# Batch 0 first: loads, layer-norm root and constants reordered at the start of a six-block decoder kernel

## The chip, the cores and the metric

The kernel runs on one core of one Trainium2 chip. The metric is the device time of one launch in microseconds (us); of the three runs shown the median is the time. TensorE is called PE, VectorE DVE, ScalarE ACT, GpSimd POOL and SyncE SP. SP and ACT each have a queue of DMAs that they issue, and issuing takes their time.

## The reference

Two decoder layers on x of shape (8, 256, 256): eight batches of 256 tokens with 256 features. `_layernorm` has no weights.

```python
x = x + _L0_attn_ref(_layernorm(x), Wq, bq, Wk, bk, Wv, bv, Wd, bd)   # 16 heads of 16, band |i-j| <= 64
x = x + _L0_xattn_ref(_layernorm(x), ctx, ctx, mask, ...)             # cross attention, key mask
x = x + _L0_ffn_ref(_layernorm(x), router_w, w1, w2, bias)            # 8 experts, top 2, capacity
x = x + _L1_attn_ref(_layernorm(x), ...)                              # neural memory, chunks of 64
x = x + _L1_xattn_ref(ctx, ctx, _layernorm(x), ...)                   # cross attention, no mask
x = x + _L1_ffn_ref(_layernorm(x), ...)                               # 8 routed experts and a shared one
```

## The kernel before

x stays in SBUF for the whole run as `X`, 128 partitions by 16 tiles of 128 tokens (two tiles, `TJ`, to a batch). Six stages update it in place. Stages 0 and 1 (self and cross attention of layer 0) run as one stream of 16 batch passes, g = 0 to 15, written by `attention_pe`, `attention_act`, `attention_dve`, `attention_pool` and `attention_sync` with `first` = 0; stage 4 (cross attention of layer 1) is a second stream of 8 passes, g = 16 to 23, by the same functions with `first` = 2. The expert layer (stage 2) and the memory layer (stage 3) stand between the two streams, the routed layer (stage 5) comes last.

The order within a stream is written by hand in slots. A pass has 16 slots, one for each head, and every function walks `slots(first)` from -26 on; `due(first, s, offset)` says that pass g does a step in slot 16 g + offset. So the passes overlap: while pass g attends, pass g+1 is normalised, transposed and projected. A step is in program order on its engine, behind all that stands in earlier slots.

One pass, with its offsets: DVE normalises the two token tiles into `xn` (-25); PE transposes them (-23); ACT copies the result to `xnT` (-22); PE projects queries and keys (-20, -19) and values (-12); ACT adds the bias and scale and makes `qT` and `kT` (-19, -18). Scores need more than bf16: each of q and k is split into three bf16 parts (`q_part`, `k_part`), by a cast on ACT, a difference on POOL (q, `query_rest`) or DVE (k, `key_rest`), a second cast on ACT, and a second difference. The parts are then stacked by DMA, six copies of q and six of k for each half f of the heads, 16 partitions each, into `qS` and `kS` in the arena; `stack` on SP issues all of them one by one (L537). PE takes the scores of a head from the stacks (-10 + head, `scores`, L636), DVE takes the row maximum (`row_max`, L426), `shift_parts` (L436, L438) splits the maxima, PE turns them, ACT copies them and sends them by DMA as two more rows of `qS`, and from slot 0 on PE computes the transposed scores with the shift (`scores_across`, L653), ACT the exponentials (L835), POOL adds halves (L510), PE attends and DVE divides. The two rows of `kS` against the shift are ones, set once to a stream by a POOL memset. POOL's `add_bias` (L495, offset -24) adds the output bias `bo` to X ahead of the residual.

Layer norm needs a reciprocal root of the variance. `norm_dve` and `norm_act` make it for all 16 tiles at once with ACT's Sqrt, a DVE reciprocal and one Newton step. Stages whose input is finished batch by batch use `moments` and `group_root` instead: 13 small DVE instructions (four on one operand and a constant, then three Newton steps of three), each waiting for the one ahead, on a group of batches, `GROUPS`.

Ahead of the first stream stands a prologue. SP loads all of x in one DMA (L1866), four weights of stage 0 (L1873), eight raw weights of the two cross attentions (L1871), and 16 small weights of later stages (L1874 to L1892). ACT issues 18 bias loads and the key mask (L1959 to L1964), waits for all the biases and scales the three bq. POOL fills the identity, the band, the cleared buffers, ones and routing constants (L1908 to L1943). DVE takes the statistics of all 16 tiles (L1981), makes the bf16 identity, constants of the memory stage and the key mask, permutes the columns of Wq and Wk (L1841) and folds bv Wd into the output bias (L1850, L1855) with two PE matmuls (`spread_bias`, L1861) between. PE waits for all that it will ever need of it before its first instruction:

```python
pe.wait_ge(s_w, 16 * 4)
pe.wait_ge(s_idb, 2)
pe.wait_ge(s_mask, 2)
pe.wait_ge(s_perm, 2)
pe.wait_ge(s_va1, 4)
pe.wait_ge(s_one, 1)
spread_bias(pe, 0, oT[:, 0], bank[5])
```

Of the kernel before, what the change touches and what calls it, by code (L numbers as in the profile page):

```python
# [19 lines left out]
P = 128  # L20
# [19 lines left out]
def decoder_kernel(nc, A, out):  # L40
    ctx = ExitStack()
    with ctx:
# [80 lines left out]
        def got(b, c):  # L123
# [80 lines left out]
        s_id, s_const, s_mask = sem("identity_ready"), sem("constants_ready"), sem("mask_ready")  # L204
        s_wt, s_wtc, s_perm = sem("weight_transposed"), sem("weight_copied"), sem("columns_permuted")
        s_va1, s_bq, s_clr = sem("ones_ready"), sem("bq_scaled"), sem("buffers_cleared")
# [17 lines left out]
        s_km, s_idb = sem("key_mask_loaded"), sem("bf16_constants_ready")  # L224
# [16 lines left out]
        s_mp, s_mpc, s_mf, s_mz = (sem(n) for n in (  # L241
            "w1_transposed", "w1T_ready", "gains_folded", "memory_zeroed"))
# [16 lines left out]
        NB = 18  # L259
# [3 lines left out]
        ROOT = {0: 0, 2: 1, 4: 2, 5: 3}  # L263
# [79 lines left out]
        GROUPS = ((0, B // 2), (B // 2, B))  # L343
# [24 lines left out]
        def attention_dve(dve, first):  # L368
            norm_dve(dve, NORM[first])
# [86 lines left out]

            for s in slots(first):
# [21 lines left out]
                for u in range(len(GROUPS)):  # L479
# [3 lines left out]
                    for part in range(3):  # L483
                        if due(first, s, 25 + part) == done_at:
                            group_root(u, part)

        def attention_pool(pool, first):
# [24 lines left out]
            for s in slots(first):  # L512
                if 0 <= s < H * STREAM[first]:
                    add_halves(base + s // H, s % H)
                if (g := due(first, s, -24)) is not None:
                    add_bias(g)
                if (g := due(first, s, -18)) is not None:
                    query_rest(g, 0)
                if (g := due(first, s, -16)) is not None:
                    query_rest(g, 1)  # L520

        def attention_sync(sp, first):
# [16 lines left out]
            def clear_rows(c):  # L539
# [4 lines left out]
                sp.dma_start(out_rows.rearrange("(h p q) d -> h p q d", h=16, p=P)[c], zeros[:, :, 0:D]).then_inc(s_oz, 16)  # L544

            if first:
                load_context(B * first)
            for s in slots(first):
# [19 lines left out]
        def attention_pe(pe, first):  # L568
# [29 lines left out]
            def project_q(g):  # L598
                L = g // B
                if g == B:  # L600
# [39 lines left out]
            def scores_across(g, i):  # L640

                cols, maskT = width(g), (band, kmaskT, None)[g // B]
                if i % 4 == 0:
                    pe.wait_ge(s_shd, 16 * (HEADS * g + i // 4 + 1))
                if g == B and i == 0:
# [84 lines left out]
            def turn_mask(g):  # L730

                pe.wait_ge(s_kc, DH * (g + 3))
                for k in range(TJ):
# [5 lines left out]
            for s in slots(first):  # L739
# [21 lines left out]
                if (g := due(first, s, -19)) is not None:  # L761
                    project_k(g)
                if (g := due(first, s, -1)) is not None:
# [11 lines left out]

        def attention_act(act, first):
            base = B * first
# [69 lines left out]
            norm_act(act, NORM[first], ACT.Exp)  # L847
# [1197 lines left out]
```

## Time and profile before

| | us |
|---|---|
| median of three runs | 1864.15 (1862.57 to 1867.26) |
| the profiled execution | 1866.19 |
| its span | 1864.5 |
| PE busy | 1604.8 (86% of the span) |
| DVE, ACT, POOL busy | 970.5, 695.0, 561.5 |

The span runs from the first to the last instruction of the profile; 1.7 us of the profiled execution lie around it. A line of the timeline gives start, duration, engine, source line, what it writes and reads, and in brackets how long its engine was idle ahead of it and for whom. `SPq` and `ACTq` are the issuing of DMAs on SP and ACT.

### The profile page before, as it was taken

Reading aid. Unit: us, or ns where it says so; the run is one execution under the profiler, and the core shown is the slowest. Engines: PE = TensorE matmul, PEld = TensorE weight load, DVE = VectorE, ACT = ScalarE, POOL = GpSimd, SP = SyncE. Lnnn points to the kernel's source line nnn. Section 1 sums busy time; section 2 is a strip of 40 time slices with the busy share of each in tenths; the row PEclk is TensorE's granted clock in tenths of the full one; section 3 lists DMA queues with packets and bytes.
Section 4 is the critical chain, followed back from the end, with each engine's and each line's share of the span. In section 5 each row is a group of like instructions: output and inputs, shape, how many; then the busy total and the mean of one; then the engine's idle time right before and its main releaser. Section 6 shows DMA issues by size and latency. Waiting matters only on the chain.

```text
span 1864.5 us, 31457 instructions
## 1 busy us (share of the span) xinstructions
PE 1604.8 (86%) x10409; PEld 1231.3 (66%) x10409; DVE 970.5 (52%) x3149; ACT 695.0 (37%) x1671; POOL 561.5 (30%) x782
## 2 busy tenths in 40 slices
PE   2798999999726999959999999999995688885999
PEld 1566666565424666648889899899884455544888
DVE  3588889888441000136544435444443488865444
ACT  2455554555311211213334334343341356553322
POOL 4466565565251110121012011120101356552000
PEclk9799999999857999979999999999996799995999
DMA  5334342223111332340000000000002222210000
GB/s 142 87 111 115 88 112 71 69 65 111 39 67 41 128 102 100 121 144 1 1 1 1 2 1 1 2 1 1 1 1 63 73 68 68 69 36 0 12 17 17
DMA packets 140167, 100.16 MB, mean 54 GB/s; under 512 B 21862, under 2 KB 133539, under 8 KB 139760
## 3 DMA queue, kind: packets, MB, share of 16 engines
q1 hardware_dynamic: 132736, 89.94, 17.0%
q0 software_dynamic: 3072, 7.45, 1.1%
q8 instruction: 82, 1.34, 0.3%
q10 hardware_dynamic: 4208, 0.86, 0.3%
q14 instruction: 69, 0.57, 0.1%
HBM read 42.11 MB, written 18.91 MB: 33 GB/s over the span
## 4 chain that ended last, share of the span: by engine, by line
PE 69%; DVE 10%; issue 7%; ACT 4%; POOL 3%; SPq 3%; DMA 2%; ACTq 1%; DVEq 0%; POOLq 0%
PE bank L1122 6%; PE bank L1134 6%; PE bank L1472 4%; PE bank L594 4%; PE bank L1774 3%; PE bank L1784 3%; PE bank L1535 3%; PE bank L696 3%; PE bank L1567 3%; PE bank L636 3%; PE bank L715 2%; SPq L537 2%; PE bank L1510 2%; DVE inverse L444 2%; PE bank L653 2%
## 5 line engine op out<-in xcount | busy, mean ns | idle before, releaser
L510 POOL TENSOR_TENSOR psums<-arena 128x256 f32<-128x256 f32 x384 | 283.5, 746 | 266.2 <-ACT arena L835 260.2
L835 ACT ACTIVATE arena<-bank 128x512 f32<-128x512 f32 (+1 forms) x384 | 211.7, 562 | 282.4 <-PE bank L653 254.4
L1424 POOL TENSOR_TENSOR arena<-arena,ones 128x256 f32<-128x256 f32 x64 | 46.5, 727 | 461.5 <-ACT arena L1657 461.4
L636 PE MATMUL bank<-arena 96*128 96x256 bf16 (+1 forms) x768 | 145.0, 272 | 42.8 <-DMA arena<-q_part 24.3
L653 PE MATMUL bank<-arena 98*128 98x256 bf16 (+1 forms) x768 | 141.4, 265 | 0.9 <-ACT arena L835 0.5
L636 PEld LDWEIGHTS bank<-arena 96*128 96x128 bf16 x768 | 56.2, 99 | 119.0 <-issue 28.9
L1472 PE MATMUL bank<-ctxs,arena 128*128 128x256 f32 (+1 forms) x512 | 120.6, 360 | 0.0
L1122 PE MATMUL bank<-oT,arena 128*128 128x512 f32 x256 | 113.8, 603 | 1.0 <-ACT oT L1152 1.0
L1134 PE MATMUL bank<-arena 128*128 128x256 f32 x512 | 112.6, 380 | 0.7 <-ACT arena L1159 0.7
L426 DVE CUSTOM_DVE_ANT_0 masked<-bank,kmask 128x256 bf16<-128x256 f32 x256 | 95.6, 418 | 26.9 <-PE bank L636 26.4
L1134 PEld LDWEIGHTS bank<-arena 128*128 128x128 f32 x512 | 96.6, 190 | 15.0 <-ACT arena L1159 1.5
L1282 DVE TENSOR_TENSOR arena<-bank,C 128x192 f32<-128x192 f32 x128 | 45.5, 355 | 116.4 <-PE bank L1498 113.6
L423 DVE TENSOR_REDUCE row_top<-bank 128x2 f32<-128x512 f32 x128 | 85.3, 683 | 38.1 <-PE bank L636 36.7
L1159 ACT ACTIVATE arena<-bank 128x512 f32<-128x512 f32 x64 | 38.2, 598 | 173.2 <-PE bank L1122 173.2
L426 DVE CUSTOM_DVE_ANT_0 masked<-bank,band 128x192 bf16<-128x192 f32 x256 | 78.9, 351 | 39.3 <-PE bank L636 38.1
L696 PE MATMUL bank<-arena,va 128*32 128x256 f32 (+1 forms) x1536 | 97.5, 372 | 1.4 <-ACT arena L835 1.4
L653 PEld LDWEIGHTS bank<-arena 98*128 98x128 bf16 x768 | 75.1, 99 | 33.8 <-ACT arena L835 2.6
L1472 PEld LDWEIGHTS bank<-ctxs,arena 128*128 128x128 f32 x512 | 90.7, 194 | 7.3 <-issue 0.2
L1084 POOL DMA_INDIRECT out_rows<-arena,target x32 | 31.2, 975 | 211.7 <-DVE arena L1055 206.8
L444 DVE RECIPROCAL inverse<-bank 128x256 f32<-128x256 f32 x48 | 84.0, 1750 | 17.7 <-PE bank L701 17.7
L1739 DVE SCALAR_TENSOR_TENSOR X<-bank,cf,X 128x256 f32 (+1 forms) x128 | 56.1, 479 | 65.0 <-PE bank L1784 65.0
L1122 PEld LDWEIGHTS bank<-oT,arena 128*128 128x128 f32 x256 | 49.5, 194 | 60.8 <-issue 59.0
(322 smaller groups left out, 3554.2 us busy)
## 6 DMA issues: line engine op xcount, KB each, us to landing
arena<-k_part SPq DMA_DIRECT2D x288, 64.0 KB, 2.4
arena<-q_part SPq DMA_DIRECT2D x288, 64.0 KB, 2.4
arena<-in_L_ffn_w SPq DMA_DIRECT2D x16, 1024.0 KB, 8.0
xe_rows<-arena SPq DMA_DIRECT2D x16, 257.0 KB, 3.6
arena<-xe_rows SPq DMA_DIRECT2D x16, 257.0 KB, 8.7
out_rows<-arena SPq DMA_DIRECT2D x16, 256.0 KB, 3.3
ctxs<-in_ctx SPq DMA_DIRECT2D x16, 256.0 KB, 3.4
X<-in_x SPq DMA_DIRECT2D x1, 2048.0 KB, 9.9
```

Source lines behind the costliest of these rows:

```text
L423: nc.vector.reduce_max(row_top[:, i, :], src[:, 0:TJ * cols].rearrange("p (j k) -> p j k", j=TJ), AX.X).then_inc(s_mx, 1)
L426: last = nc.vector.tensor_tensor_reduce(masked[:, i % 2, j, 0:cols], src[:, j * cols:(j + 1) * cols], mask[:, j, 0:cols], 1.0, -3.0e38, AL ...
L444: nc.vector.reciprocal(inverse[:], bank[4 + f][:, S:2 * S]).then_inc(s_rc, 1)
L510: nc.gpsimd.tensor_tensor(psums[:, i % 8, :], probsT[:, i % 8, 0, :], probsT[:, i % 8, 1, :], ALU.add).then_inc(s_ps, 1)
L594: last = nc.tensor.matmul(to[:, m * S:(m + 1) * S], w[:, k, m * P:(m + 1) * P], x_[:, k, :], start=k == 0, stop=k == DH - 1)
L636: last = nc.tensor.matmul(bank[i % 2][:, j * cols:(j + 1) * cols], qS[0:STACK, g % 2, head_of(i), j * P:(j + 1) * P], kS[0:STACK, g % 2, h ...
L653: last = nc.tensor.matmul(to[:, k * cols:(k + 1) * cols], kS[0:SHIFTED, g % 2, head_of(i), k * P:(k + 1) * P], qS[0:SHIFTED, g % 2, head_o ...
L696: nc.tensor.matmul(bank[4 + f][32 * c:32 * c + 32, span(cols, k)], va[:, g % 2, k, 4 * f + c, HD * s:HD * s + 32], probsT[:, (4 * r + c) % ...
L835: nc.scalar.activation(to, frm, ACT.Exp).then_inc(s_ex, 1)
L1122: last = nc.tensor.matmul(bank[2 + f % 2][:], w1[:, r, k, f * P:(f + 1) * P], xeT[:, k, :], start=k == 0, stop=k == DH - 1)
L1134: last = nc.tensor.matmul(bank[4 + c // 2][:, (c % 2) * D:(c % 2 + 1) * D], hT[:, f, c * P:(c + 1) * P], w2[:, r, f, :], start=f == 0, sto ...
L1472: last = nc.tensor.matmul(to[:, 0:cols], w[:, k, :], x_[:, k, S - cols:S], start=k == 0, stop=k == DH - 1)
```

## The change

SP loads x in two pieces: batch 0 ahead of the weights of stage 0, batches 1 to 7 behind them. The 16 small loads leave the prologue and go out one to three at a time in slots 16 g + 11 (`load_small`). ACT issues only the biases of stage 0 first, waits for these six, scales one bq and touches Exp; the other biases and the key mask (13 DMA issues) go out in slot -10, and their scaling follows in slot 20. DVE takes the statistics of batch 0 alone and roots them with `group_root` on a new group (0, 1); the permuted weights, the bf16 identity, the folded bias, the other 14 tiles' statistics and their root (group (1, 8)) stand in slots -24 to -13, the key mask in slot 8 and the memory constants in slot 24. PE has no prologue left; its waits stand at the instructions that need them, and `spread_bias` in slot -18. For pass 0 ACT issues the q parts 1 and 2 of the stack (`stack_queries`, six DMAs), and `stack` on SP takes q ahead of k everywhere. `add_bias` moves from offset -24 to -13. The memset of the two rows of ones is written as fp32 over the same bytes, half as many elements, and for the second stream it stands in slot -15, behind the first two `query_rest`, with PE's wait for it at the first `scores_across`. Several semaphores are merged.

```diff
-        GROUPS = ((0, B // 2), (B // 2, B))
+        GROUPS = ((0, 1), (1, B), (0, B // 2), (B // 2, B))
+        ROOTS = {0: (2, 3), 2: ()}
...
         def attention_dve(dve, first):
-            norm_dve(dve, NORM[first])
+            if first:
+                norm_dve(dve, NORM[first])
...
+            if not first:
+                dve.wait_ge(s_x, 16)
+                first_stats(0, TJ)
+                moments(0, 0)
+                for part in range(3):
+                    group_root(0, part)
             for s in slots(first):
...
+                if s == -24 and not first:
+                    permute_weights()
+                    dve.wait_ge(s_const, 1)
+                    nc.vector.tensor_copy(identb[:], ident[:]).then_inc(s_idb, 1)
+                if s == -23 and not first:
+                    dve.wait_ge(s_b0, 16 * 6)
+                    output_bias_scaled(dve, 0, oT[:, 0])
+                if s == -22 and not first:
+                    dve.wait_ge(s_xrest, 16)
+                    first_stats(TJ, NT)
+                if s == -15 and not first:
+                    moments(0, 1)
+                    group_root(1, 0)
+                if s == -14 and not first:
+                    output_bias_added(dve, 0, bank[5])
+                    group_root(1, 1)
+                if s == -13 and not first:
+                    group_root(1, 2)
+                if s == 8 and not first:
+                    dve.wait_ge(s_b, 16 * 13)
+                    nc.vector.tensor_scalar(kmask[:], kmask8[:], MASKED, None, ALU.mult).then_inc(s_idb, 1)
+                if s == 24 and not first:
+                    chunk_constants()
...
+        ONE_TWICE = 1.0019378662109375
+        def shift_ones(pool, n):
+            nc.gpsimd.memset(arena[STACK:SHIFTED, 4096:8192], ONE_TWICE).then_inc(s_one, 1)
+            pool.wait_ge(s_one, n)
...
-                if (g := due(first, s, -24)) is not None:
+                if (g := due(first, s, -13)) is not None:
                     add_bias(g)
...
+                if s == -15 and first:
+                    pool.wait_ge(s_qpart, NPART * (base + 1))
+                    shift_ones(pool, 2)
...
-                    for stack_, part, terms, split in ((kS, k_part, K_TERM, s_kpart), (qS, q_part, Q_TERM, s_qpart)):
+                    for stack_, part, terms, split in ((qS, q_part, Q_TERM, s_qpart), (kS, k_part, K_TERM, s_kpart)):
+                        if g == 0 and t and stack_ is qS:
+                            continue
...
+                        if u:
+                            load_small(g)
...
+            def stack_queries(f):
+                for t in (1, 2):
+                    act.wait_ge(s_qpart, (1, 3, 4)[t])
+                    for i, term in enumerate(Q_TERM):
+                        if term == t:
+                            act.dma_start(qS[16 * i:16 * i + 16, 0, 8 * f:8 * f + 8], q_part[:, t, f, :]).then_inc(s_stk[f], 16)
...
+                    if s == (-15, -13)[f] and not first:
+                        stack_queries(f)
                 if (g := due(first, s, -11)) is not None:
                     values(g)
+                if s == -10 and not first:
+                    for i in (1, 2):
+                        load_biases(act, i)
+                    act.dma_start(kmask8[:], A["mask_1x1xSxS2_bk1"][0, 0].rearrange("(j p) k -> p j k", p=P)).then_inc(s_b, 16)
...
-            sp.dma_start(X[:], A["x"].rearrange("b (j p) d -> p (b j) d", p=P)).then_inc(s_x, 16)
+            sp.dma_start(X[:, 0:TJ], x_rows[:, 0:TJ]).then_inc(s_x, 16)
...
+                if i == 0:
+                    sp.dma_start(X[:, TJ:NT], x_rows[:, TJ:NT]).then_inc(s_xrest, 16)
...
-            pe.wait_ge(s_one, 2)
             attention_pe(pe, 2)
```

DVE ahead of pass 0's scores, from the prologue's last constants to the first `xn`, before (names are the tiles of the section above):

```order
L1995 TENSOR_SCALAR kmask<-kmask 128x512 [waits key_mask_loaded]
L1841 COPY Wq<-arena 128x4x8x16 [waits weights_loaded,biases_loaded]
L1841 COPY Wk<-arena 128x4x8x16
L1850 TENSOR_SCALAR oT<-Wo,bv 128x256 [waits buffers_cleared]
L1850 TENSOR_SCALAR oT<-Wo,bv 128x256
L1855 TENSOR_TENSOR bo<-bo,bank 128x256 [waits bv_Wo_summed]
L269 BN_AGGR mv<-stats 128x2 [waits stats_ready]
L269 BN_AGGR mv<-stats 128x2 x15
L271 TENSOR_SCALAR var_eps<-mv 128x16 [waits moments_ready]
L273 RECIPROCAL rstd<-std 128x16 [waits std_ready]
L276 TENSOR_TENSOR newton<-rstd 128x16 [waits rstd_step]
```

The same place on DVE now, from the last link of batch 0's root to the first key difference:

```order
L397 SCALAR_TENSOR_TENSOR rstd<-newton,rstd 128x2 [waits group_root_step]
L378 TENSOR_SCALAR xn<-X,mv,rstd 128x256 [waits group_root_step]
L378 TENSOR_SCALAR xn<-X,mv,rstd 128x256
L1977 COPY Wq<-arena 128x4x8x16 [waits weights_loaded]
L1977 COPY Wk<-arena 128x4x8x16
L492 CAST identb<-ident 128x128 [waits identity_and_band_ready]
L1987 TENSOR_SCALAR oT<-Wo,bv 128x256 [waits first_biases_loaded]
L1987 TENSOR_SCALAR oT<-Wo,bv 128x256
L461 BN_STATS stats<-X 128x6 [waits other_rows_loaded]
L461 BN_STATS stats<-X 128x6 x13
L415 TENSOR_TENSOR kT<-kT,k_part 128x512 [waits key_split]
```

The normalised tokens of batch 0 moved ahead of the permuted weights, the folded bias and 14 of the 16 statistics, and these now stand between `xn` and the first key difference.

ACT from the first cast of k of pass 0 to the copy of pass 1's `xnT`, before:

```order
L809 CAST k_part<-kT 128x512 [waits kT_ready]
L814 CAST q_part<-qT 128x512 [waits query_split]
L814 CAST k_part<-kT 128x512 [waits key_split]
L819 COPY va<-bank 128x16x2x16 [waits v_projected]
L782 COPY xnT<-bank 128x512 [waits v_projected,xn_transposed]
```

The same place on ACT now, from the second cast of k on:

```order
L937 CAST k_part<-kT 128x512 [waits key_split]
L898 DMA arena<-q_part 16x8x256 [waits query_split]
L898 DMA arena<-q_part 16x8x256
L898 DMA arena<-q_part 16x8x256 [waits query_split] x2
L898 DMA arena<-q_part 16x8x256
L898 DMA arena<-q_part 16x8x256 [waits query_split]
L942 COPY va<-bank 128x16x2x16 [waits v_projected]
L884 DMA bq<-in_L_xattn_bq 128x1x1 x2
L886 DMA bk<-in_L_xattn_bk 128x1x1 x2
L887 DMA bv<-in_L_xattn_bv 128x2x1
L888 DMA bo<-in_L_xattn_bo 128x256
```

Behind these stand the same six issues for the other cross attention, the key mask's, and then the copy of pass 1's `xnT`: 19 DMA issues moved in between.

SP at the first stack, half f = 0 of pass 0, now:

```order
L2009 DMA arena<-in_L_xattn_Wo 128x2x256
L600 DMA arena<-q_part 16x8x256 [waits query_split]
L600 DMA arena<-q_part 16x8x256 x2
L600 DMA arena<-k_part 16x8x256 [waits key_split]
L600 DMA arena<-k_part 16x8x256 x2
L600 DMA arena<-k_part 16x8x256 [waits key_split]
L600 DMA arena<-k_part 16x8x256
L600 DMA arena<-k_part 16x8x256 [waits key_split]
```

Before, this half had twelve issues on SP, three of k ahead of the first of q; three of q now come first and three others went to ACT.

## Rows read from the trace of the kernel before

**Rows 1.** The chain of waits in order of time, start of the span (start, us, what).
```profile
15.08 6.99 DMA kmask<-in_mask_1x1xSxS_bk
```

**Rows 2.** Timeline of the first 31 us, all engines.
```profile
0.81 0.45 SPq L1866 DMA_DIRECT2D X<-in_x  x1
0.82 1.34 ACTq L1959 DMA_DIRECT2D bq<-in_L_attn_bq  x2
...
2.97 3.51 POOL L1919 MEMSET arena<- 128x4096 f32 x1
...
6.42 1.38 POOL L1920 MEMSET va<- 128x1536 f32 x1
...
10.21 6.92 POOL L1943 MEMSET arena<- 2x8192 bf16 x1
...
10.72 5.32 DVE L1981 BATCH_NORM_STATS2 stats<-X 128x6 f32<-128x256 f32 x16 [10.72 <-DMA X<-in_x]
...
15.08 0.62 ACTq L1964 DMA_DIRECT2D kmask<-in_mask_1x1xSxS_bk  x1
...
15.96 1.26 DVE L1983 CAST identb<-ident 128x128 bf16<-128x128 f32 x1
...
22.43 0.62 DVE L1841 COPY Wq<-arena 128x512 f32<-128x512 f32 x1
...
29.81 0.17 DVE L276 TENSOR_TENSOR newton<-rstd 128x16 f32<-128x16 f32 x1
30.02 0.17 DVE L278 TENSOR_TENSOR newton<-newton,var_eps 128x16 f32<-128x16 f32 x1
...
30.65 0.73 DVE L376 TENSOR_SCALAR xn<-X,mv,rstd 128x256 f32<-128x256 f32 x2
```

**Rows 3.** Timeline from the first transposed tokens to pass 1's first scores.
```profile
32.59 0.59 ACT L782 COPY xnT<-bank 128x512 f32<-128x512 f32 x1 [1.59 <-PE bank L565]
33.23 3.78 PE L594 MATMUL bank<-xnT,Wq 128*128 128x256 f32 x8 [0.68 <-ACT xnT L782]
...
40.56 0.62 ACT L809 CAST k_part<-kT 128x512 bf16<-128x512 f32 x1
...
41.20 1.95 SPq L537 DMA_DIRECT2D arena<-k_part  x3
...
41.93 0.62 ACT L814 CAST k_part<-kT 128x512 bf16<-128x512 f32 x1 [0.24 <-DVE kT L413]
...
50.74 0.82 PE L636 MATMUL bank<-arena 96*128 96x192 bf16 x4 [9.37 <-DMA arena<-q_part]
...
54.34 0.59 ACT L782 COPY xnT<-bank 128x512 f32<-128x512 f32 x1 [11.31 <-PE bank L565]
...
73.42 0.50 PE L636 MATMUL bank<-arena 96*128 96x192 bf16 x2 [3.11 <-DMA arena<-q_part]
```

**Rows 4.** The page's DMA issues: count, KB each, median us from issue to landing.
```profile
ctxs<-in_ctx SPq DMA_DIRECT2D x16, 256.0 KB, 3.4
```

**Rows 5.** DMA issues of the first 60 us, same columns.
```profile
Wo<-in_L_attn_Wd SPq DMA_DIRECT2D x1, 256.0 KB, 10.3
...
bo<-in_L_attn_bd ACTq DMA_DIRECT2D x1, 128.0 KB, 6.7
```

**Rows 6.** Timeline at the start of the second stream.
```profile
1433.24 6.92 POOL L1950 MEMSET arena<- 2x8192 bf16 x1 [39.20 <-DVE X L1328]
...
1435.21 4.99 DVE L271 TENSOR_SCALAR var_eps<-mv 128x16 f32<-128x16 f32 x1
...
1444.45 1.09 PE L580 MATMUL bank<-ident,ctxs 128*128 128x128 f32 x4 [0.87 <-DMA ctxs<-in_ctx]
...
1463.76 1.04 PE L636 MATMUL bank<-arena 96*128 96x256 bf16 x4 [9.30 <-DMA arena<-q_part]
...
1485.09 0.39 PE L636 MATMUL bank<-arena 96*128 96x256 bf16 x2 [1.17 <-DMA arena<-q_part]
```

**Rows 7.** Line view of L436: ns min/median/max over the run.
```profile
L436 DVE TENSOR_SCALAR shift<-row_top x96: 170/414/1241, 54.3 to 1663.0; 128x8 bf16<-128x8 f32 x96
```

More of the change, by code:

```diff
@@ L455, in add_residual, with first_stats, permute_weights, chunk_constants @@
                 residual_stats(dve, b, n)
+            def first_stats(lo, hi):
+                for t in range(lo, hi):
+                    nc.vector.bn_stats(stats[:, t, :], X[:, t, :]).then_inc(s_bst, 1)
+            def permute_weights():
+                dve.wait_ge(s_w, 16 * 4)
+                for w in range(2):
+                    permute((Wq, Wk)[w][0][:], stage[:, w], nc.vector.tensor_copy).then_inc(s_perm, 1)
+            def chunk_constants():
+                for u in range(2):
+                    rows, others = slice(CH * u, CH * u + CH), slice(CH * (1 - u), CH * (1 - u) + CH)
+                    nc.vector.memset(half[rows, u, :], 1.0).then_inc(s_chunk, 1)
+                    nc.vector.memset(half[others, u, :], 0.0).then_inc(s_chunk, 1)
+                nc.vector.memset(own[:], 0.0).then_inc(s_chunk, 1)
+                dve.wait_ge(s_chunk, 5)
+                for kt in range(TJ):
+                    for u in range(2):
+                        nc.vector.memset(own[CH * u:CH * u + CH, kt, 2 * kt + u:2 * kt + u + 1], 1.0).then_inc(s_chunk, 1)
+            if not first:
[4 more added lines that the diff above has]
+                    group_root(0, part)
             for s in slots(first):
@@ L478, in attention_dve @@
                     output_bias_added(dve, g - 3, bank[6])
-                for u in range(len(GROUPS)):
+                for u in ROOTS[first]:
                     done_at = GROUPS[u][1] - 1
@@ L644, in scores_across @@
                     pe.wait_ge(s_shd, 16 * (HEADS * g + i // 4 + 1))
+                if g == base and i == 0:
+                    pe.wait_ge(s_one, 1 + first // 2)
                 if g == B and i == 0:
@@ L762, in attention_pe @@
                     project_k(g)
+                if s == -18 and not first:
+                    pe.wait_ge(s_clr, 8)
+                    pe.wait_ge(s_idb, 1)
+                    pe.wait_ge(s_const, 3)
+                    spread_bias(pe, 0, oT[:, 0], bank[5])
                 if (g := due(first, s, -1)) is not None:
@@ L845, in copy_weights @@
                     nc.scalar.copy(dst[:], raw_).then_inc(s_wtc, 1)
-            norm_act(act, NORM[first], ACT.Exp)
+            if first:
+                norm_act(act, NORM[first], ACT.Exp)
             for s in slots(first):
@@ L862, in attention_act @@
                     next_parts(g, k_part, kT, s_kpart)
+                for f in range(DH):
+                    if s == (-15, -13)[f] and not first:
+                        stack_queries(f)
                 if (g := due(first, s, -11)) is not None:
                     values(g)
+                if s == -10 and not first:
+                    for i in (1, 2):
+                        load_biases(act, i)
+                    act.dma_start(kmask8[:], A["mask_1x1xSxS2_bk1"][0, 0].rearrange("(j p) k -> p j k", p=P)).then_inc(s_b, 16)
+                if s == 20 and not first:
+                    act.wait_ge(s_b, 16 * 13)
+                    for i in (1, 2):
+                        nc.scalar.mul(bq[i][:], bq[i][:], HD ** -0.5).then_inc(s_bq, 1)
+                    act.wait_ge(s_bq, 3)
                 for r in range(HEADS):
@@ L1922, in _ @@
             nc.gpsimd.memset(cfs[:], 0.0).then_inc(s_clr, 1)
-            nc.gpsimd.memset(ones[:], 1.0).then_inc(s_va1, 1)
-            nc.gpsimd.memset(which[:, 0:HD], 1.0).then_inc(s_va1, 1)
-            nc.gpsimd.memset(which[:, HD:2 * HD], 0.0).then_inc(s_va1, 1)
-            nc.gpsimd.memset(which[:, 2 * HD:3 * HD], 1.0).then_inc(s_va1, 1)
+            nc.gpsimd.memset(ones[:], 1.0).then_inc(s_clr, 1)
+            nc.gpsimd.memset(which[:, 0:HD], 1.0).then_inc(s_clr, 1)
+            nc.gpsimd.memset(which[:, HD:2 * HD], 0.0).then_inc(s_clr, 1)
+            nc.gpsimd.memset(which[:, 2 * HD:3 * HD], 1.0).then_inc(s_clr, 1)
             nc.gpsimd.memset(lower[:], 1.0).then_inc(s_id, 1)
@@ L1942, in _ @@
             pool.wait_ge(s_rc0, 4)
[L1943 to L1945 removed]
+            shift_ones(pool, 1)
             attention_pool(pool, 0)
```

138 lines of the change are left out of this document (59 added, 79 removed).

## The prediction

> **What bounds the kernel now.** I read three views. First the chain of waits, in order of time, for the first 60 us: it goes along ACT's queue of bias loads to the landing of the key mask [rows 1], over DVE and ACT to the first projections, and along SP's issues of stack DMAs to the first scores. Then the timeline of the same stretch, which says who stands idle and for whom. Last, the timeline around the second stream's start, as the change touches that too. The page's share of busy PE (86%) is no guide here: PE does nothing of weight before the first projection at 33.23 us [rows 3], and its first scores come at 50.74 us, after 9.37 us of waiting for a stack DMA. From there on PE is nearly always busy, so an earlier start moves all that follows, and what happens beside busy PE is worth little. The gain is thus a sum over places: when the first projection starts, when the scores of pass 0 and of pass 1 start, and the same for the second stream.
>
> **The first projection.** It needs xnT and permuted weights, and was held by all of x (landed at 10.72), the key mask (15.08 + 6.99 = 22.07, behind 18 bias loads on ACT), the folded bias and a root by way of ACT [rows 1, 2]. The change takes these from its path. What is late next?
>
> Batch 0 of x is 256 KB, issued at 0.8. The nearest row is the context load of the same size, 3.4 us from issue to landing [rows 4]: 4.2 us. The two statistics at 5.32/16 = 0.33 us each, plus about 0.3 us for the two aggregates, end at 5.2. The root's 13 links each wait for the one ahead; the spacing of the present Newton links is 30.02 - 29.81 = 0.21 us [rows 2], so 13 x 0.21 = 2.7 us alone, then xn 0.73 us: 8.6 us.
>
> But POOL is filling buffers then. When POOL's memset of the ones ran from 1433.24 for 6.92 us, DVE's var_eps, an instruction on 16 numbers a partition, took 4.99 us and ended with it, at 1440.20 [rows 6]; the bf16 identity at 15.96 took 1.26 us and ended 0.09 us behind the memset that ended at 17.13 [rows 2]. So a DVE instruction on one operand waits for a running POOL memset. The root's first four links are of this kind and now meet the memsets: the arena's, to 6.48; va's, 1.38; and two of a sixth of its size, about 0.3 each (estimates by size). One link passes behind each: 6.48 + 1.38 + 0.6 + 4 x 0.17 = 9.2 us. The nine Newton links have two operands; no row here shows such an instruction against a memset. Bounds: 0 and one POOL instruction each, which comes to at most 1.5 us more. I take 0: 9.2 + 9 x 0.21 = 11.1 us. By then POOL, which before began the memset of ones at 10.21 [rows 2] and has itself lost about 0.7 us to the links, has begun it: half as many elements, so half of 6.92 us, to about 14.4. If xn waits for it, as the other one-operand instructions did, it ends at 14.4 + 0.73 = 15.1.
>
> The Trainium skill (SBUF — State Buffer, "Who interferes with whom") says that copy, cast and tensor_scalar in a two-port mode contend with GpSimd, fully blocked for the whole instruction, and that a DVE instruction with two SBUF inputs contends only with a GpSimd instruction that reads SBUF. By it the blocked links agree with the two rows, and the nine Newton links pass beside memsets. By the same page a moved root under memsets is the wrong place for it.
>
> From xn on I take the distances of before: from the start of xn's end (30.65 + 0.73 = 31.38) to the first projection are 33.23 - 31.38 = 1.85 us [rows 2, 3]. **17.0 us against 33.23: 16.2 us gained.** What could be later: the permuted copies, two at 0.62 us [rows 2] beside the transposes, free once the memset ends; their weights, which even before landed at 5.04 + 10.3 = 15.3 us behind all of x [rows 5] and now stand ahead of seven eighths of it; the six biases, 4.34 + 6.7 = 11.0 us before [rows 5], which ACT needs ahead of the copy of xnT (a table load and two small activations, hidden while DVE waits). None reaches 16. DVE's moved work is covered as well: cast, folded bias and 14 statistics of 0.33 us, 5.4 us from about 16, end at 21.5, and the first key difference is not due before the first cast of k, 41.18 - 16.2 = 25.0 [rows 3]. If the projection came 3.5 us earlier this cover would be gone.
>
> **Pass 0 to pass 1.** Call the end of the first k cast K0 (41.18 before). SP issued 12 DMAs from there, 1.95/3 = 0.65 us each, and PE began at K0 + 9.6 [rows 3]. Now three of q go ahead of K0, three are ACT's, six stay: PE begins about K0 + 6. That 3.6 us looks like a gain but is not one, since what follows is pass 1's xnT, and ACT now has 19 DMA issues ahead of it. ACT ends the second cast of k at K0 + 1.37, six stack issues at 0.65 make 5.3, the copy of va 0.6, 13 loads at 0.65 make 14.4. Before, ACT started that copy at 54.34 = K0 + 13.16, after 11.31 us of idling for PE [rows 3]. So the wait for the transposes is replaced by ACT's own queue: **1.2 us lost**. The price of an issue is bounded by 0.65 from below and by the crowded prologue from above: 19 issues from 0.82 to 15.70 [rows 2], 0.78 each, which would make it 3.7 us. I take 0.65, as the 19 now run after the bulk loads. Below zero is excluded: the copy cannot start before K0 + 14.
>
> Pass 1's stack: q's three first issues go out while k is still being made. ACT makes and casts k behind q and SP is idle in that time, so I let all three (3 x 0.65 = 1.95 us) leave the path; bounds 0 and that. PE waited 3.11 us there [rows 3], so **2.0 us are gained** and about 1 us stays.
>
> **The second stream.** The memset no longer stands ahead of the norm, so var_eps is 4.8 us earlier. That hides nothing of use: PE's context transposes at 1444.45 wait for the context's DMA, issued by SP behind six feed-forward loads, and the projection waits for them [rows 6]. Worth 0 (bounds 0 and the 0.87 us of that wait). Queries before keys is worth three issues again at the first scores, where PE waits 9.30 us, and PE's 1.17 us at the next pass's [rows 6]: 1.95 + 1.17 = **3.1 us gained**. Bounds 1.9 and 4.
>
> **What lies beside busy PE.** Small loads, 2 issues or so in a gap of SP's: 0. The memory constants in slot 24 and the key mask in slot 8: ten instructions, at the 0.17 us of the shortest in rows 7 some 1.7 us of DVE once, 0 to 1.7 on the path; 0 taken, as PE seldom waits for DVE there. `add_bias` from slot 8 to slot 3 of each of 24 passes: it now falls in a gap of POOL while DVE divides; taken as 0, bounds in the rivals.
>
> **Sum.** 16.2 - 1.2 + 2.0 + 3.1 = 20.1 us. The profiled execution took 1866.19 us, 2.0 above the median of 1864.15; from it 1846.1, from the median **1844.0 us**, which I give.
>
> **The rivals.**
> (A) The memsets do not hold the root: its two-number links, and xn, slip between them. Then xn ends at 8.6, the biases (11.04) become last, ACT copies xnT from about 11.5 and the projection starts at 12.2, with DVE's statistics just in time for K0. 33.23 - 12.2 = 21.0 in place of 16.2: 1839 us. For it: links on 2 numbers are not in the trace. Against it: the two blocked rows.
> (B) ACT's queue costs more than I took, since biases are 128 transfers of 4 bytes and the queue can push back: at 1.2 us an issue the train of 19 loses 11.6 us instead of 1.2, and pass 1's copy is that late: about 1854 us. For it: only the crowd of the prologue, 0.78 on average.
> (C) Slower than before: the bias add in slot 3 collides with DVE's maxima. POOL's bias add reads SBUF, and L436 ranges from 170 to 1241 ns [rows 7], so 1.07 us can be lost at a hit; it decides from 20.1/24 = 0.84 us a pass, and at 1.07 in all 24 passes costs 25.7 us: 1870 us. Against it: the bias add stands next to a `shift_parts` now (slots 8 and 9) and afterwards two slots ahead of one (3 and 5), so collisions should become fewer.
> (D) The change doesn't move the end: some later stage's start hangs on a transfer or a clock of its own and takes the 20 us back. Against it: the zeroed rows and expert weights are issued in the same slots and move along. About 1863 us.
>
> **How the numbers follow.** Forecast (with the two-operand links blocked or not) 0.55, A 0.25, B 0.12, C 0.03, D 0.05. 0.3% of 1864 is 5.6 us, about what a measurement of this kernel can tell from no change. A, B and the forecast are all faster by more: 0.92; D the same: 0.05; C slower: 0.03. The forecast's own bounds: +1.5 (links), +2.5 (issues), +1.7 (DVE constants), -0.9 and -1 (the second stream), -1.6 (xn not held, only the permuted copies). The range from 1836 to 1851 takes these in, and A with its own spread; it leaves out B, C, D and some of the tails, 2 in 10.
>
> **What would show it.** The first projection (L594's place) at 17.0, with xn ending near 15.1 right behind POOL's halved memset: at 12 it was A. Long first links of the root, ending with the memsets. On ACT 13 back-to-back issues between va and pass 1's xnT, with PE idle ahead of its shifts. Pass 1's first scores waiting about 1 us for a DMA, the second stream's first scores about 7.4 us. It would be wrong if the first projection came past 19 us (weights or biases late), if ACT's issues took over 0.8 us, or if the time from one pass to the next changed.

## The result and the profile after

The changed kernel takes 1831.01 us (median of 4 runs, 1830.53 to 1831.66) against 1865.7 us of the kernel before beside it (1862.57 to 1868.58): the ratio is 0.9821, 95% interval 0.9808 to 0.9835. That is 34.7 us, where 20 were forecast and the range allowed 28. The profiled execution of after took 1831.66 us (span 1829.9), that of before 1866.19.

The timeline of after, from the start to pass 1's first scores (start, us, engine, line, operation, and in brackets the idle time before it and what ended it):

```profile
3.59 0.75 DVE L461 BATCH_NORM_STATS2 stats<-X 128x6 f32<-128x256 f32 x2 [3.59 <-DMA X<-in_x]
4.66 4.65 DVE L397 TENSOR_SCALAR var_eps<-mv 128x2 f32<-128x2 f32 x1
10.20 3.51 POOL L542 MEMSET arena<- 2x4096 f32 x1
10.28 0.16 DVE L397 TENSOR_TENSOR newton<-newton,std 128x2 f32<-128x2 f32 x1
10.48 0.16 DVE L397 SCALAR_TENSOR_TENSOR rstd<-newton,rstd 128x2 f32<-128x2 f32 x1
...
11.85 2.32 DVE L378 TENSOR_SCALAR xn<-X,mv,rstd 128x256 f32<-128x256 f32 x2
15.50 0.58 ACT L905 COPY xnT<-bank 128x512 f32<-128x512 f32 x1 [3.08 <-PE bank L659]
16.23 0.77 PE L688 MATMUL bank<-xnT,Wq 128*128 128x256 f32 x1 [0.82 <-ACT xnT L905]
...
24.53 4.01 ACTq L898 DMA_DIRECT2D arena<-q_part  x6
31.35 0.82 PE L732 MATMUL bank<-arena 96*128 96x192 bf16 x4 [6.52 <-DMA arena<-k_part]
...
37.23 0.59 ACT L905 COPY xnT<-bank 128x512 f32<-128x512 f32 x1 [8.06 <-issue]
37.91 0.37 PE L778 MATMUL bank<-identb,shift 128*8 128x128 bf16 x2 [2.25 <-issue]
...
54.29 0.34 PE L732 MATMUL bank<-arena 96*128 96x192 bf16 x2 [1.46 <-DMA arena<-k_part]
```

Against [rows 2, 3]: the first link of the root is held for 4.65 us, the Newton links run in steps of 0.20 us beside a running fill, xn is held by that fill (2.32 us in place of 0.73), and the first projection starts at 16.23 and not 33.23. ACT's copy for pass 1 comes at 37.23, straight behind its DMA issues, and not at 54.34.

The same events in both traces, and the gain that has built up by then:

| event | before | after | gain | forecast |
|---|---|---|---|---|
| first projection | 33.23 | 16.23 | 17.0 | 16.2 |
| copy of xnT, pass 1 | 54.34 | 37.23 | 17.1 | 15.0 |
| end of the wait for pass 1's stack | 73.42 | 54.29 | 19.1 | 17.0 |
| copy of xnT, pass 2 | 81.59 | 59.97 | 21.6 | 17.0 |
| memory stage, batch 0 added to X | 971.25 | 952.68 | 18.6 | 17.0 |
| memory stage, last batch added to X | 1432.49 | 1401.34 | 31.2 | 17.0 |
| first scores of the second stream | 1463.76 | 1430.57 | 33.2 | 19.0 |
| span | 1864.5 | 1829.9 | 34.6 | 20.1 |

So most of what the forecast lacks came inside the memory stage, whose code the change leaves alone but for the name of one semaphore. DVE's timeline of **before**, where that stage goes from batch 1 to batch 2, and who waited for it:

```profile
1041.78 0.69 DVE L1328 TENSOR_TENSOR X<-X,bank 128x512 f32 x1 [6.47 <-PE bank L1535]
1042.62 0.75 DVE L295 BATCH_NORM_STATS2 stats<-X  x2 [0.16 <-DVE X L1328]
1046.17 0.73 DVE L1276 TENSOR_SCALAR xn<-X,mv,rstd 128x256 f32 x2 [2.80 <-issue]
1048.33 0.42 DVE L1291 COPY arena<-bank 128x256 f32<-128x256 f32 x1 [1.42 <-issue]
...
1048.80 0.78 PE L1497 MATMUL bank<-arena 128*128 128x193 f32 x2 [4.08 <-DVE arena L1291]
...
1118.27 0.69 DVE L1328 TENSOR_TENSOR X<-X,bank 128x512 f32 x1 [6.47 <-PE bank L1535]
```

The same place in **after**:

```profile
1023.35 0.69 DVE L1464 TENSOR_TENSOR X<-X,bank 128x512 f32 x1 [6.46 <-PE bank L1671]
1024.20 0.75 DVE L295 BATCH_NORM_STATS2 stats<-X  x2 [0.15 <-DVE X L1464]
1025.26 0.73 DVE L1412 TENSOR_SCALAR xn<-X,mv,rstd 128x256 f32 x2 [0.31 <-issue]
1025.91 0.42 DVE L1427 COPY arena<-bank 128x256 f32<-128x256 f32 x1
...
1094.17 0.69 DVE L1464 TENSOR_TENSOR X<-X,bank 128x512 f32 x1 [6.47 <-PE bank L1671]
```

"Issue" is time in which an engine waits for nothing that the profile shows. The place is the top of DVE's loop over pairs of batches, reached by the branch back. In before it happens at both branches back (the second time with 2.88 and 1.25 us of idle), PE waits 7.9 us in all, and its granted clock falls: it is 0.83 in the ten us from 1048.80 on and in those from 1195.70 on. The stretch from one batch to the next is 76.5 us (1041.78 to 1118.27), where after takes 70.8 (1023.35 to 1094.17) at a clock of 1.00.

A second piece is the clock behind a wait. Before, PE waited 3.11 us for pass 1's stack [rows 3] and then ran at half clock; after, it waited 1.46 us and ran on at full clock. The windows behind the two waits (us, busy and count by engine, granted clock, DMA share, GB/s), first before:

```profile
73.40:79.70 6.30, 6.28 (x44) 3.42 (x45) 2.62 (x15) 1.34 (x3) 1.45 (x2) 0.50 0.40 99
```

and after:

```profile
54.30:59.50 5.20, 4.88 (x59) 3.15 (x60) 3.65 (x18) 2.10 (x5) 2.17 (x3) 1.00 0.42 103
```

From the wait's end to the next copy of xnT it took 8.17 us before (81.59 - 73.42) and 5.68 after: 2.5 us of clock (1.2 against 2.4 GHz), on top of the 2.0 us of the stack.

### The profile page after: what moved, and what is told of

It is laid out like the page before. It is cut to its first block, busy times and chain, and to the rows that moved or that the text cites. A ratio compares the mean times of both kernels' runs of the same rounds, so it can differ in the third digit from the quotient of the medians.

```text
span 1829.9 us, 31479 instructions
## 1 busy us (share of the span) xinstructions
PE 1597.5 (87%) x10409; PEld 1229.4 (67%) x10409; DVE 956.9 (52%) x3169; ACT 691.9 (38%) x1668; POOL 553.1 (30%) x782
## 4 chain that ended last, share of the span: by engine, by line
PE 66%; issue 10%; DVE 9%; POOL 7%; ACT 4%; DMA 2%; SPq 1%; POOLq 0%; DVEq 0%; ACTq 0%
PE bank L1258 6%; PE bank L1270 6%; POOL psums L568 4%; PE bank L1608 4%; PE bank L1910 4%; PE bank L1920 3%; PE bank L688 3%; PE bank L1671 3%; PE bank L1703 3%; PE bank L794 3%; PE bank L1646 2%; PE bank L732 2%; PE bank L813 2%; PE bank L1624 2%; DVE inverse L446 2%
## 5 line engine op out<-in xcount | busy, mean ns | idle before, releaser
L446 DVE RECIPROCAL inverse<-bank 128x256 f32<-128x256 f32 x48 | 84.0, 1750 | 16.2 <-PE bank L799 16.2
```

Source lines behind the costliest of these rows:

```text
L446: nc.vector.reciprocal(inverse[:], bank[4 + f][:, S:2 * S]).then_inc(s_rc, 1)
```

## Experiments

**1. The place of DVE's code.** In the built program that loop has 345 instructions. Before, its first is DVE's number 2235, counted from 0; after, 2256, as the change puts 21 more ahead of it. The first experiment moves it by those 21 and changes nothing else; the next three move it on in the kernel after.

```diff
             each(dve, pair, E // 2 - 1)
+            for _ in range(42):
+                dve.wait_ge(s_rc0, 4)
```

> The kernel before, with 42 waits on a long-passed semaphore put into DVE's program ahead of the last pair of experts, where DVE stands idle for 14 us; two waits make one instruction, so DVE's later code stands 21 instructions further on, exactly where it stands in the kernel after. Nothing else changes. Theory P (place of the code): twice in the memory stage of before, at 1044.9 and 1192.0 us, DVE stood 2.8 and 1.3 us for nothing but its own issue at the top of the loop over pairs of batches, and the stage lost 5.65 us each time with the clock that fell; with the loop 21 instructions further on this goes, 11.3 us, to about 1854.4 us against 1865.7. Rival S (the start: the memory stage is shorter because it begins 20 us earlier, or because the small loads moved): 1865.7, within 2 us, and the two stops stay.

Measured: 1851.59 us (1850.95 to 1853.02), ratio to before 0.9933 (0.9915 to 0.9952): some 13 us from instructions that do nothing. DVE's timeline there:

```profile
1042.21 0.76 DVE L295 BATCH_NORM_STATS2 stats<-X  x2 [0.15 <-DVE X L1330]
1043.27 0.74 DVE L1278 TENSOR_SCALAR xn<-X,mv,rstd 128x256 f32 x2 [0.30 <-issue]
1043.92 0.42 DVE L1293 COPY arena<-bank 128x256 f32<-128x256 f32 x1
```

The stops are gone, and from batch 1 to batch 2 it takes 70.85 us. The start was not touched, so rival S falls. The memory stage, from batch 0's addition to the last one's, takes 448.65 us there and 448.66 in after, against 461.24 in before. What the change does apart from that is about the distance from here to after: 1851.59 - 1831.01 = 20.6 us (the kernels before beside the two took 1864.73 and 1865.7).

With 470 and 200 such waits in the kernel after, two to an instruction:

> The kernel after, with 235 such instructions (470 waits) in DVE's two idle gaps of the last pair of experts, which puts the loop's start 256 instructions behind its place in before. Theory P, if what counts is the place within a block of 256 instructions: the two stops of about 4.2 us at the top of the loop come back, each with up to 1.5 us of fallen clock: 1831.0 + 8.4 to 11.3 = 1839.4 to 1842.3 us. The Trainium skill (Runtime: NRT & Kernel Launch, Instruction fetch mechanics) says that an engine's code is fetched in blocks of 256 instructions, two of which are held, and that a branch to a block not held waits for its fetch; by it the loop of 345 instructions is free of it where it lies in two blocks and not where it lies in three. Rival S: 1831.0, within 2 us. If the waits themselves cost more than DVE's gap, the last pair of experts gets longer, and not the memory stage.

> The kernel after, with 100 such instructions in the first of those gaps: the control of the padding. Theory P with blocks of 256: the loop now starts about 114 instructions into a block and ends at 459, still within two: no stops, 1831.0 us within 2. If any shift away from the present place brings the stops back, or if the padding itself costs: 1839 to 1842, or the last pair of experts longer.

Measured: 1840.68 us (1840.06 to 1841.63) with 235 instructions, 1837.09 (1832.94 to 1839.16) with 100. With 235, both stops are back in their places:

```profile
1027.04 0.73 DVE L1417 TENSOR_SCALAR xn<-X,mv,rstd 128x256 f32 x2 [2.83 <-issue]
1029.00 0.42 DVE L1432 COPY arena<-bank 128x256 f32<-128x256 f32 x1 [1.23 <-issue]
```

With 100, the control, the first is there and the second is not:

```profile
1025.68 0.74 DVE L1414 TENSOR_SCALAR xn<-X,mv,rstd 128x256 f32 x2 [2.82 <-issue]
1026.34 0.42 DVE L1429 COPY arena<-bank 128x256 f32<-128x256 f32 x1
```

A shift of 21 + 235 = 256 gives what 0 gave, so the place counts by blocks of 256 instructions. In before the second stop lies between xn and the copy, so a block's edge does too, some seven instructions behind the loop's top: the loop lies in three blocks, and each of the first two is waited for. After, the loop starts 14 behind that edge. With 100 more it still lies in two blocks, and yet the first is waited for. The Trainium skill (Runtime: NRT & Kernel Launch, "Instruction fetch mechanics") says that an engine holds two blocks of 256 instructions, filled in order, and that a taken branch to a block not held waits for its fetch. The runs agree on the 256 and on three blocks; by that rule the loop in two blocks would not wait, but with 100 more it did, and there the measurement decides. A run between the two:

> The kernel after with 50 instructions more on DVE ahead of the memory stage, between the kernel after (no stops at the top of the loop) and the one with 100 more (a stop of 2.8 us, twice). Theory P in the form that the run with 100 more left it: what counts is how far behind a block's edge the loop ends, since the block of its first instruction is given up some way into the next but one fetched; the loop ends 102 instructions behind the edge in the kernel after (no stop) and 202 behind it with 100 more (stop), here 152. So either two stops of 2.8 us and 1834 to 1837 us, or none and 1831.0; a stop of another length, or one behind the loop's first instructions too, would speak against it.

Measured: 1836.0 us (1832.29 to 1838.82), with stops of 2.95 and 3.06 us, again at the first place alone:

```profile
1027.75 0.73 DVE L1414 TENSOR_SCALAR xn<-X,mv,rstd 128x256 f32 x2 [2.95 <-issue]
1028.40 0.42 DVE L1429 COPY arena<-bank 128x256 f32<-128x256 f32 x1
```

So this loop is free of it when its branch stands 102 instructions behind the second block's start, and not at 152 or 202. That the next block is fetched over the first one by then would fit; no row shows the fetch itself.

**2. Queries ahead of keys in the stack.** One part alone in before, and undone in after:

```diff
-                    for stack_, part, terms, split in ((kS, k_part, K_TERM, s_kpart), (qS, q_part, Q_TERM, s_qpart)):
+                    for stack_, part, terms, split in ((qS, q_part, Q_TERM, s_qpart), (kS, k_part, K_TERM, s_kpart)):
```

> The kernel before with one part of the change alone: SP's stack issues of queries ahead of those of keys, in every pass. Theory W: the first scores of pass 0 start about as before (the last stack lands no earlier there, 12 issues in either order), PE's wait for the stack of pass 1 falls from 3.11 us to about 1.2, and the half clock behind it, 2.5 us, goes; the second stream's first scores and next pass gain 3.1 us: 1864.7 - 2.0 - 2.5 - 3.1 = 1857.1 us. Without the clock 1859.6. If the order is worth nothing: 1864.7. DVE's two stops in the memory stage stay, since its code does not move.

> The kernel after, with SP's stack issues of keys ahead of those of queries again in every pass but the first one of the first stream (as before has it). Theory W (waits and the clock they cost): PE's wait of 1.46 us in pass 0 for the stack of pass 1 becomes about 3.4 us, and PE then runs at half clock for 6 us, as it did behind the wait of 3.11 us in before, which costs 2.5 us more; the second stream's first scores and next pass lose 3.1 us: 1831.0 + 2.0 + 2.5 + 3.1 = 1838.6 us. Rival: the waits cost their length alone, 1836.1. Second rival: the order of the stack is worth nothing, 1831.0, and the 4.5 us between the two xnT copies came from elsewhere.

Measured: 1858.65 us (1854.10 to 1863.39, 7 runs) alone in before, ratio 0.997 (0.9956 to 0.9984), a gain of 3 to 8 us, which holds both figures of theory W, with the clock and without; undone in after 1832.43 (1830.37 to 1840.27), ratio to before 0.9828 (0.9807 to 0.9849), which after's 0.9821 can't be told from. PE's waits for stacks in the profiled execution of the first:

```profile
49.77 0.82 PE L636 MATMUL bank<-arena 96*128 96x192 bf16 x4 [7.38 <-DMA arena<-k_part]
...
70.34 0.34 PE L636 MATMUL bank<-arena 96*128 96x192 bf16 x2 [1.74 <-DMA arena<-k_part]
...
1459.76 1.03 PE L636 MATMUL bank<-arena 96*128 96x256 bf16 x4 [7.38 <-DMA arena<-k_part]
```

and of the second:

```profile
55.33 0.50 PE L732 MATMUL bank<-arena 96*128 96x192 bf16 x2 [3.31 <-DMA arena<-q_part]
...
1438.15 1.03 PE L732 MATMUL bank<-arena 96*128 96x256 bf16 x4 [9.30 <-DMA arena<-q_part]
```

The window behind the first of these two, columns as above:

```profile
55.33:60.90 5.57, 5.57 (x41) 2.87 (x42) 2.23 (x13) 0.98 (x2) 1.19 (x2) 0.50 0.43 105
```

The waits at pass 1's stack and at the second stream are those of theory W in both kernels, 1.4 to 1.9 us more or less at each place. Against theory W, pass 0's first scores gained too: they came 15.46 us behind the first projection (49.77 - 34.31) with queries first, 17.51 in before. Half clock comes and goes with the longer wait: with keys first in after it follows (from pass 1's copy of xnT to pass 2's 26.9 us against 22.7 in after), with queries first in before it is gone (clock 1.00 from 70.34 to 76.01 us, 5.67 us from the wait's end to the next copy). The times carry a gain in before; in after they show some 1 us, with a spread that leaves out theory W's 7.6. Its four runs lie 10 us apart: the profiled one, which carries the loss on (3.5 us at pass 2's copy, 3.7 at batch 0 of the memory stage), is the slowest, two are as fast as after. Without a trace of those, why stays open. Other clock stretches are a candidate: seven runs of before that share a chip range from 1859.78 us at a mean clock of 0.938 to 1866.24 at 0.934.

**3. What holds the first projection.** All of x loaded first again, the rest as in after:

```diff
-  sp.dma_start(X[:, 0:TJ], x_rows[:, 0:TJ]).then_inc(s_x, 16)
+  sp.dma_start(X[:], x_rows).then_inc(s_x, 16)
```

> The kernel after with x loaded whole and first, in one transfer, as in before; the root of batch 0, the order of the biases and all else stay. Theory M (the fills set the place of the root, not the load of batch 0): x lands at 10.7 us, the statistics, the aggregates and the 13 links end at about 14.4, xn at 15.1, the weights of q and k, behind all of x, land at 15.3 and are permuted by 16.5, the first projection starts at about 17 in place of 16.23: loses about 0.8 us, 1831.8. Rival L (loading batch 0 first is what brought the gain of the start): batch 0 lands 7.1 us later, and the end moves by about as much, 1838.

Measured: 1831.21 us (1828.83 to 1833.95), the same as after. From its timeline:

```profile
10.38 0.75 DVE L461 BATCH_NORM_STATS2 stats<-X 128x6 f32<-128x256 f32 x2 [10.38 <-DMA X<-in_x]
11.45 2.28 DVE L397 TENSOR_SCALAR var_eps<-mv 128x2 f32<-128x2 f32 x1
16.14 0.73 DVE L378 TENSOR_SCALAR xn<-X,mv,rstd 128x256 f32<-128x256 f32 x2
18.93 0.77 PE L688 MATMUL bank<-xnT,Wq 128*128 128x256 f32 x1 [0.82 <-ACT xnT L905]
```

The statistics start 6.8 us later, the first projection only 2.7, as the fills hold the root either way; by pass 2 the loss is 1.0 (60.98 against 59.97). The early load is thus 2.7 of the start's 17.0 us at most, and none of it shows in the time; what is left for the rest are the key mask, the biases and the batch's own root, which weren't tried apart. Now the other way, POOL's fills behind the root (the edit, cut here, also moves half of the 14 statistics and ACT's wait for the fills):

```diff
+            pool.wait_ge(s_const, 3)
+            shift_ones(pool, 1)
+            pool.wait_ge(s_perm, 2)
             nc.gpsimd.memset(arena[:, 8192:12288], 0.0).then_inc(s_clr, 1)
...
-            shift_ones(pool, 1)
             attention_pool(pool, 0)
...
-            act.wait_ge(s_clr, 4)
             attention_act(act, 0)
```

> The kernel after with POOL's fills put behind the root of batch 0: only the shift ones (3.5 us) are filled at once, and POOL waits for the permuted weights before the other fills; half of the other 14 statistics stand behind the first key differences, and ACT waits for the fills ahead of the values and not at its start. Theory M (the fills hold the root, the biases are next): var_eps ends at about 6.6 and not at 9.31, xn at 9.8 and not 14.17, the copy of xnT waits for the scaled bias at 12.2 and starts at 12.4, the first projection starts at about 13.1 in place of 16.23. Of these 3.1 us DVE's later statistics may give back up to 1.5: 1827.9 to 1829.5 us. Rival: weights or biases hold it anyway, first projection past 15.5 and 1831.

Measured: 1824.66 us (1821.68 to 1828.74), ratio to before 0.979 (0.9772 to 0.9808): 6.55 us under the 1831.21 us of the kernel with x loaded whole, measured beside it.

```profile
4.64 1.99 DVE L397 TENSOR_SCALAR var_eps<-mv 128x2 f32<-128x2 f32 x1
9.03 0.73 DVE L378 TENSOR_SCALAR xn<-X,mv,rstd 128x256 f32<-128x256 f32 x2
11.80 0.57 ACT L906 COPY xnT<-bank 128x512 f32<-128x512 f32 x1
12.51 0.77 PE L689 MATMUL bank<-xnT,Wq 128*128 128x256 f32 x1 [1.51 <-ACT xnT L906]
30.96 1.06 PE L733 MATMUL bank<-arena 96*128 96x192 bf16 x4 [1.85 <-DVE row_top L428]
33.80 0.59 ACT L906 COPY xnT<-bank 128x512 f32<-128x512 f32 x1 [7.89 <-PE bank L660]
```

The first projection is 3.7 us earlier, pass 1's copy 3.4, as theory M has it, with the bias next in line. The median fell by more than these 3.4; the profiled run (1828.74), the slowest of the four, lies 2.9 under after's, so the rest was not traced.

**4. ACT's train of issues.** Six of the 13 loads moved to where ACT is idle:

```diff
                     copy_transposed(g)
+                    if g == 0:
+                        load_biases(act, 1)
...
-                    for i in (1, 2):
-                        load_biases(act, i)
+                    load_biases(act, 2)
```

> The kernel after with six of ACT's 13 loads issued right behind the first copy of xnT, where ACT stands idle for 3.93 us, so that seven are left between the copy of va and pass 1's copy of xnT. Theory T (ACT's issues hold that copy): the issues end at about 33.2 us, the copy follows the transposes at about 35.3 and not at 37.23, the issue gap of PE (2.25 us) goes, and the end comes 1.9 us earlier: 1829.1. Rival: the copy is earlier, but PE then waits that much longer for the stack of pass 1 (1.46 us now), since that hangs on the casts and not on ACT's loads: 1831.

Measured: 1828.06 us (1826.47 to 1829.78), ratio 0.9814 (0.9798 to 0.983). The copy now follows the transposes, and the stack is waited for less, not more:

```profile
34.90 0.59 ACT L905 COPY xnT<-bank 128x512 f32<-128x512 f32 x1 [5.93 <-PE bank L659]
...
51.12 0.34 PE L732 MATMUL bank<-arena 96*128 96x192 bf16 x2 [0.85 <-DMA arena<-k_part]
```

That is 2.3 us at the copy and 3.2 behind the stack (51.12 against 54.29). The ratio can't be told from after's 0.9821, so for this one the trace shows the gain and the time alone does not. Both together:

> The kernel after with the two changes that each made it faster: POOL's fills behind the root of batch 0, and six of ACT's 13 loads behind the first copy of xnT. Theory (the two lie behind each other on the path): the first projection starts at about 12.5 us and pass 1's copy of xnT, which waited for ACT's issues until 33.80 with the fills alone, follows PE's transposes at about 33.0 (those now wait for DVE's first maxima, 1.85 us), so 0.8 us on top of the fills: 1824.7 - 0.8 = 1823.9 us; if each gives what it gave alone, 1824.7 - 3.0 = 1821.7. Rival: six more DMA issues from 12 us on crowd the other rows of x, the statistics end later and the gain of the fills goes: 1828.

Measured: 1826.29 us (1822.90 to 1828.25, 5 runs), ratio 0.9806 (0.9792 to 0.982): with the fills alone it can't be told apart, and it lies between theory and rival. Pass 1's copy came at 32.77, but pass 2's at 57.55 against 56.02 with the fills alone: PE waited 1.76 us for the stack, and its clock fell behind that wait (0.76 from 50.39 to 57.55 us), where it stayed at 1.00 behind the 0.69 us with the fills alone.

**5. The parts taken at nothing.** `add_bias` back in slot 8 and the second stream's fill back ahead of its norm:

```diff
-                if (g := due(first, s, -13)) is not None:
+                if (g := due(first, s, -24)) is not None and g:
                     add_bias(g)
...
-                if s == -15 and first:
-                    pool.wait_ge(s_qpart, NPART * (base + 1))
-                    shift_ones(pool, 2)
```

> The kernel after with the two edits undone that I took at 0: add_bias back in slot 8 of each pass (but for the first pass, whose output bias is not ready then), and the second stream's fill of the shift ones back ahead of its norm. If both are worth 0: 1831.0 within 1 us, with var_eps of the second stream about 4.8 us long again and the first scores of the second stream no later than now against the end of the memory stage (the context's DMA covers it). If the slot of add_bias is worth something, each pass between two copies of xnT gets longer or shorter by the same amount, 16 to 24 times: seen at 0.1 us a pass.

Measured: 1831.75 us (1830.59 to 1832.33), ratio 0.9834 (0.9821 to 0.9847), the same as after. Its second stream:

```profile
1404.97 1.58 DVE L271 TENSOR_SCALAR var_eps<-mv 128x16 f32<-128x16 f32 x1
...
1414.25 1.08 PE L673 MATMUL bank<-ident,ctxs 128*128 128x128 f32 x4 [4.32 <-DMA ctxs<-in_ctx]
```

From the last batch's addition to the context transposes it is 11.98 us (1414.25 - 1402.27) against 12.06 in after (1413.40 - 1401.34): the context's DMA ends last in both. var_eps is longer, but 1.58 us and not the 4.8 expected, against 0.17 in after.

## Why the prediction was wrong

**The step that failed** stands in "What bounds the kernel now": "From there on PE is nearly always busy, so an earlier start moves all that follows". The memory stage did not just move along. From batch 0's addition to the last one's it took 461.24 us before and 448.66 after: 12.6 us where the sum has no term. DVE's stops at the top of its loop were in the trace of before, 8.4 us under "issue", and 21 added DVE instructions took them away: some 13 us of the whole time by experiment 1. No rival had it either; D looked at later stages, but only for something that takes the gain back.

**The sum itself** was 20.1 us, and from the kernel with the loop moved to after it is 20.6. That the two agree so well is in part luck, as errors of both signs meet in it. Term by term:

- First projection, 16.2: measured 17.0. The rule on one-operand instructions held, and the two-operand links ran beside the fill, as taken. But var_eps did not slip in behind one fill: it ended with the whole train of them, at 9.31, and the links at 11.81 in place of 11.1. xn's end, 14.17, was still set by the halved fill, which ended at 13.71 and not at 14.4: POOL lost nothing to the links, where the sum took 0.7. The Trainium skill (SBUF — State Buffer, "Who interferes with whom") says that tensor_scalar in a two-port mode and GpSimd block each other for a whole instruction, and that two SBUF inputs contend only with a GpSimd instruction that reads SBUF; the trace agrees on both kinds, with 4.65 us for the one and 0.20 a step for the other. Rival A is out. Experiment 3 adds that the time shows nothing of batch 0's early load, which the prediction took as needed.
- ACT's train, -1.2: measured about 0 (17.0 gained ahead of it, 17.1 behind). The size was off by the place: the six stack issues began 0.77 us behind K0 (24.53 - 23.76) and not 1.37, and the copy of va ran beside the issues, so the copy of xnT came at K0 + 13.47, which the prediction had excluded (not before K0 + 14). The 13 issues took 0.66 us each, so rival B's 1.2 us is out. As a mechanism it is there: with six loads fewer the copy is 2.3 us earlier.
- Pass 1's stack, +2.0: the stretch up to the wait's end gave 2.0, the wait itself 1.65 of them; the half clock behind it, 2.5 us more, was not in the sum.
- The second stream, +3.1: from the memory stage's end to the span's end 34.6 - 31.2 = 3.4 us came, 2.0 of them at the first scores. Experiment 2 shows the wait of 9.30 with keys first, 7.4 with queries first.
- `add_bias` and the fill, 0: 0 by experiment 5. Rival C is out.

So the start had gained 17.1 + 2.0 + 2.5 = 21.6 us by pass 2, but only 18.6 is left at batch 0 of the memory stage. Two stretches at half clock fell in between in after and not in before: the granted clock is 0.83 in 438 to 448 and in 879 to 889 us, against 1.00 in 459 to 469 and in 871 to 931 of before, the same places. That they are the 3.0 us is an estimate by their size; why they fell there is not shown. Another 1.4 came back in the memory stage's last batch, where no code differs.

## What to carry to other kernels

Ahead of any stage costed at "it moves along", look in the waits for idle time that ends in "issue" at the top of a loop: there the place of the code may decide, and an edit that adds or takes away instructions ahead of it on that engine can switch it on or off, as 21 did here. Instructions that do nothing, put ahead of the loop, tell. Price a wait of TensorE with the clock behind it, from a row where such a wait stands. Put POOL's fills behind a root whose first links have one operand: here the first projection came 3.7 us earlier.

## What was not expected of the hardware

- Behind a branch back DVE stood idle for 2.75 to 3.06 us (0.3 where it did not stop), and 1.2 to 1.4 more where the loop lay in three blocks of 256 instructions. With 235 instructions more, each of the two made the stretch between batches 5.6 us longer, clock included (76.4 against 70.8 us).
- A wait-only instruction takes DVE at most about 0.09 us (75 of them in an idle stretch of 6.64 us).
- One DVE instruction on 2 numbers a partition stood for 4.65 us, until the last of eleven POOL fills in a row had ended (4.66 to 9.31).
